# Three queues for the second half of x, a store split of 9 to 7, the general part placed first on two engines, and a warm-up in two parts

## The chip, the cores and the metric

The kernel runs on 1 core of one Trainium2 chip. A core has five engines that run their own instruction streams and meet only at semaphores: TensorE (PE) multiplies matrices, VectorE (DVE) and ScalarE (ACT) do elementwise work, GpSimd (POOL) does a little of it too, and SyncE (SP) issues most of the DMAs. ScalarE and GpSimd can issue DMAs as well. The metric is the time of one execution on the device in microseconds (us), the median of several runs; lower is better.

## The reference

x has 128 entries of 32 tokens with 512 features, in f32. Each entry has a LoRA index `itok_B_2_6` between 2 and 6. First comes a gated feed-forward layer with LoRA terms, then a layer with 2-bit weights on rows scaled by their largest value, and a residual sum:

```python
gate = x @ W_gate.T + SCALE * (x @ A_gate[idx].T) @ B_gate[idx].T     # F = 1376 columns
up   = x @ W_up.T   + SCALE * (x @ A_up[idx].T)   @ B_up[idx].T
act  = silu(gate) * up
down = act @ W_down.T + SCALE * (act @ A_down[idx].T) @ B_down[idx].T # back to 512
amax = clip(max(abs(down), axis=-1), 1e-5)
out  = x + (down / amax) @ (levels[weight_2bit]).T * (amax * weight_scale) + bias
```

## The kernel before

The entries are sorted by their LoRA index at the start (`make_plan`, VectorE and one TensorE product), and the places of the sorted entries are kept in SBUF (`plan`). If every group of 16 entries needs at most two different LoRAs, a flag is 1 and all five engines branch into their `wide_program`; otherwise they branch into their `general_program`. For these inputs the wide one runs. In every engine the branch is written as `if flag == 1: wide, else: general`, and so the wide code stands first in its instruction stream and the general code behind it. Whoever runs the first branch jumps over the second one at its end (the COMPARE_BRANCH rows of L715, L1110, L1526, L1884).

The wide program works on 8 tiles of 512 tokens (16 entries). Tile 0 is written out, tiles 1 to 7 are a loop on each engine, and then there is an ending. A product in f32 is done in three passes over numbers split in a high and a low part: ScalarE makes the high part by a conversion, VectorE the low part by a subtraction.

In a tile F is cut into 11 chunks (the first has 96 columns, and 32 columns of LoRA A beside them; the others have 128). For each chunk TensorE computes gate and up (12 matmuls each, L1711, in tile 0 for the first two chunks by token halves, L1721), adds the LoRA terms from t (L1753), and multiplies the product act into `pw_down` (L1784, four row blocks of 128 tokens) and into `pw_td` (L1773). When all chunks of a tile are through, td is copied, summed, masked and split (L983, L1343, L1346, L987, L1350), and L1794 (`wide_first_down`) closes the four row blocks. Each row block s is then scaled by the reciprocal of its largest value (`wide_scales` on VectorE, L1372 to L1379, and `wide_normalise` on ScalarE, L1017), transposed on TensorE (L1801), split (L1022 on ScalarE, L1384 on VectorE), multiplied by the 2-bit weights (L1809) and written out by VectorE (L1391). For tiles 0 to 6 all this lies between the chunks of the next tile; for the last tile it stands alone at the end, in an order written out by hand in each engine's `wide_program`.

The start: the weights arrive in chunks, and in tile 0 each chunk is loaded (`load_wgu`, L331; `load_wd`, L337), its high part converted (`split_hi_wgu`, L837), its low part subtracted (`split_lo_wgu`, L1119). SyncE and ScalarE load x's first half (8 entries, L321, `x_raw`) ahead of the branch. Behind it SyncE loads entries 0 to 2 of the second half (`x_more`) and ScalarE entries 3 to 7 (`FROM_ACT = 3`). ScalarE works strictly in its written order: the conversion of x's first half, its five loads, the conversion of the second half (L963), the loads of chunk 2 and of two W_down chunks, the LoRA B conversions, the conversion of chunk 2, and then t's four conversions (L978). TensorE warms up behind its branch with 24 matmuls of 256 columns that nobody reads, L1702, as soon as chunk 1 is split.

The end: SyncE stores entries 0 and 1 of each row block (`store_wide`, L383), ScalarE entries 2 and 3. Each store writes one entry (64 KB) to a place that a register holds; a register is loaded from `plan` by `entry_at` (L309), and `store_wide` loads the registers of its block before it waits for the block:

```python
def store_wide(eng, tile, s, entries=range(SUB_ENTRIES)):
    places = [entry_at(eng, wide_place(tile, SUB_ENTRIES * s + e)) for e in entries]
    eng.wait_ge(out_ready, WSUBS * tile + s + 1)
```

SyncE then waits until all stores have landed, leaves the branch, and all engines meet at an end barrier (L79 in the rows).

## Time and profile before

| | |
|---|---|
| median of 3 runs | 915.73 us (915.69 to 917.09) |
| profiled execution, its own time | 916.88 us |
| its span, first to last instruction | 914.9 us |
| TensorE matmuls, busy | 887.8 us, 97% of the span |
| VectorE, ScalarE, GpSimd busy | 350.2, 260.2, 83.1 us |
| mean granted clock of TensorE | 0.995 of full speed |
| DMA | 45.38 MB, 50 GB/s in the mean |

The span is shorter than the execution's own time by 1.98 us. A busy share is taken over the whole span; this kernel has stages with different limits, and the two ends of the run look unlike its middle. "Idle before" in a row is how long the engine stood before that instruction, and the name behind the arrow is what released it. Rows of a sequencer (SPq, ACTq, PEldq) are register, branch and DMA-issuing instructions, which are not counted as busy.

### The profile page before, as it was taken

The numbers are of one execution on the slowest core, as the hardware profiler recorded it, in microseconds if no ns is written. First come the engines' busy times: TensorE is split into PE (matmuls) and PEld (weight loads), VectorE is DVE, ScalarE is ACT, GpSimd is POOL, SyncE is SP. The second block draws the span as 40 slices with busy tenths as digits, with TensorE's granted clock in tenths as the row PEclk, the third lists the DMA queues.
The fourth block names the chain that finished last, engine by engine and source line by source line (L and its number), as shares of the span: only waits on it lengthen the run. The fifth ranks groups of instructions, "written<-read, shape, count | busy, mean of one in ns | idle before, by whom it ended". The sixth has DMA issues, their size and how long they took to land.

```text
span 914.9 us, 13762 instructions
## 1 busy us (share of the span) xinstructions
PE 887.8 (97%) x3978; PEld 718.3 (79%) x3978; DVE 350.2 (38%) x754; ACT 260.2 (28%) x448; POOL 83.1 (9%) x112
## 2 busy tenths in 40 slices
PE   4899999999999999999999999999999999999994
PEld 4788888888788888888878888888888888788873
DVE  3755264233442235323443224522264233542233
ACT  2533252212421125211342114311152222421111
POOL 0011003000030000310003100111003000201100
PEclk9999999999999999999999999999999999999998
DMA  4564110201112011110211111111111201210001
GB/s 121 169 195 114 39 56 25 56 24 33 50 32 67 12 44 50 41 46 11 56 52 38 35 29 43 50 47 35 29 42 42 55 23 32 62 30 23 11 15 49
DMA packets 45221, 45.38 MB, mean 50 GB/s; under 512 B 13168, under 2 KB 31728, under 8 KB 45168
## 3 DMA queue, kind: packets, MB, share of 16 engines
q1 hardware_dynamic: 42592, 41.65, 16.8%
q10 hardware_dynamic: 2512, 3.08, 1.1%
q14 instruction: 43, 0.35, 0.1%
q0 software_dynamic: 64, 0.13, 0.1%
q8 instruction: 10, 0.16, 0.1%
HBM read 36.44 MB, written 8.39 MB: 49 GB/s over the span
## 4 chain that ended last, share of the span: by engine, by line
PE 94%; DMA 1%; DVE 1%; ACT 1%; ACTq 0%; issue 0%; SPq 0%; DVEq 0%
PE pw_up L1711 26%; PE pw_gate L1711 24%; PE pw_down L1784 24%; PE ps_misc L1809 6%; PE pw_td L1773 4%; PE pw_down L1794 2%; PE pw_up L1753 2%; PE ps_misc L1711 2%; PE pw_gate L1753 2%; PE ps_misc L1801 1%; DMA rows<-w_gu 1%; DMA x_more<-x_feat 0%; DVE scales L1372 0%; DMA x_raw<-x_feat 0%; DMA plan_room<-places 0%
## 5 line engine op out<-in xcount | busy, mean ns | idle before, releaser
L1784 PE MATMUL pw_down<-wd,wact_split 128*128 128x512 f32 x960 | 232.5, 391 | 0.0
L1711 PE MATMUL pw_up<-wxs,wgu 128*128 128x512 f32 x948 | 229.4, 391 | 0.0
L1784 PEld LDWEIGHTS pw_down<-wd,wact_split 128*128 128x128 f32 x960 | 180.3, 188 | 44.4
L1711 PE MATMUL pw_gate<-wxs,wgu 128*128 128x512 f32 x864 | 212.5, 395 | 0.0
L1711 PEld LDWEIGHTS pw_up<-wxs,wgu 128*128 128x128 f32 x948 | 178.5, 188 | 38.5
L1711 PEld LDWEIGHTS pw_gate<-wxs,wgu 128*128 128x128 f32 x864 | 161.1, 189 | 33.4 <-DVE wgu L1119 0.4
L1358 DVE TENSOR_TENSOR wact_full<-pw_up,wact_full 128x512 f32<-128x512 f32 (+1 forms) x87 | 60.0, 690 | 295.1 <-PE pw_up L1753 292.8
L997 ACT ACTIVATE wact_full<-pw_gate 128x512 f32<-128x512 f32 (+1 forms) x80 | 47.7, 597 | 276.3 <-PE pw_gate L1753 276.3
L1009 ACT ACTIVATE wact_split<-wact_full 128x512 fp32r<-128x512 f32 x80 | 50.5, 631 | 69.9 <-DVE wact_full L1358 69.8
L1363 DVE TENSOR_TENSOR wact_split<-wact_full,wact_split 128x512 fp32r<-128x512 f32 x80 | 55.8, 697 | 26.3 <-ACT wact_split L1009 26.3
L800 POOL TENSOR_TENSOR rows<-rows,bias 128x512 f32<-128x512 f32 x28 | 35.8, 1288 | 220.8 <-DMA rows<-x_tok 219.6
L1809 PE MATMUL ps_misc<-wq,wdt_split 128*128 128x512 f32 x224 | 55.3, 389 | 0.0
L1773 PE MATMUL pw_td<-wact_split,wad_split 128*32 128x512 f32 (+1 forms) x160 | 50.4, 396 | 0.0
L777 POOL TENSOR_TENSOR wgu_first<-wa_raw,scales 128x64 fp32r<-128x64 f32 x28 | 8.6, 336 | 445.9 <-DMA wa_raw<-a_gu 445.9
L1809 PEld LDWEIGHTS ps_misc<-wq,wdt_split 128*128 128x128 f32 x224 | 42.1, 188 | 8.7
L1391 DVE SCALAR_TENSOR_TENSOR rows<-ps_misc,scales,rows 128x512 f32<-128x512 f32 x28 | 21.0, 751 | 71.8 <-PE ps_misc L1809 57.5
L972 ACT ACTIVATE wb_split<-low_room 64x256 fp32r<-64x256 f32 x40 | 16.8, 420 | 97.2 <-PE pw_up L1753 97.2
L1753 PE MATMUL pw_up<-wt_split,wb_split 96*128 96x512 f32 (+1 forms) x87 | 34.1, 392 | 0.0
L1384 DVE TENSOR_TENSOR wdt_split<-ps_misc,wdt_split 128x512 fp32r<-128x512 f32 x28 | 19.3, 689 | 37.5 <-ACT wdt_split L1022 37.5
L1753 PE MATMUL pw_gate<-wt_split,wb_split 96*128 96x512 f32 (+1 forms) x80 | 31.7, 397 | 1.9 <-DVE wt_split L1338 1.9
L972 ACT ACTIVATE wb_split<-wb_raw 64x256 fp32r<-64x256 f32 (+1 forms) x48 | 18.6, 404 | 46.4 <-PE pw_up L1753 46.0
L978 ACT ACTIVATE wt_split<-wact_full 32x512 fp32r<-32x512 f32 x32 | 20.1, 630 | 39.4 <-DVE wact_full L1333 38.8
(126 smaller groups left out, 668.0 us busy)
## 6 DMA issues: line engine op xcount, KB each, us to landing
out<-rows SPq DMA_DIRECT2D x120, 64.0 KB, 1.6
rows<-x_tok SPq DMA_DIRECT2D x112, 64.0 KB, 1.8
rows<-w_gu SPq DMA_DIRECT2D x8, 512.0 KB, 4.3
x_raw<-x_feat SPq DMA_DIRECT2D x60, 64.0 KB, 1.7
x_more<-x_feat SPq DMA_DIRECT2D x59, 64.0 KB, 1.8
wb_raw<-b_rows SPq DMA_DIRECT2D x32, 92.0 KB, 2.8
low_room<-b_rows SPq DMA_DIRECT2D x32, 80.0 KB, 2.5
rows<-w_down SPq DMA_DIRECT2D x9, 256.0 KB, 3.9
```

Source lines behind the costliest of these rows:

```text
L800: pool.tensor_tensor(wx_res[:, s % 2, :], wx_res[:, s % 2, :], bias[:, :], ALU.add).then_inc(residual_biased, 1)
L972: nc.scalar.activation(wb_split[0:2 * PAIR, f % 2, :, 0:WIDTHS[f]], wb_raw_chunk(f), ACT.Copy).then_inc(b_hi, 1)
L997: nc.scalar.activation(wact_full[0:w, f % 2, :], gate_bank(f)[0:w, :], ACT.Silu).then_inc(silu_done, 1)
L1009: nc.scalar.activation(wact(HI, f), wact_full[0:WIDTHS[f], f % 2, :], ACT.Copy).then_inc(act_hi, 1)
L1358: nc.vector.tensor_tensor(wact_full[0:w, f % 2, :], up_bank(f, first)[0:w, :], wact_full[0:w, f % 2, :], ALU.mult).then_inc(act_done, 1)
L1363: nc.vector.tensor_tensor(wact(LO, f), wact_full[0:WIDTHS[f], f % 2, :], wact(HI, f).bitcast(F32), ALU.subtract).then_inc(act_lo, 1)
L1391: nc.vector.scalar_tensor_tensor(wout[:, s, :], bank, ascale[:, s:s + 1], residual, ALU.mult, ALU.add).then_inc(out_ready, 1)
L1711: last = nc.tensor.matmul(bank, w, wxs[:, xp, k, :], start=(n == 0 and k == 0), stop=False, skip_group_check=(f == 0))
L1753: nc.tensor.matmul(bank[0:w, :], wb_split[0:STACK, f % 2, g, 0:w], wt_split[0:STACK, g, :], start=False, stop=True, skip_group_check=(f == ...
L1773: last = nc.tensor.matmul(pw_td[0:m, :], wad_split[0:w, f % 2, 0:m], wact(part, f), start=(f == 0 and part == HI), stop=(f == FC - 1 and p ...
L1784: last = nc.tensor.matmul(pw_down[:, s, :], wact(ap, f)[:, s * P:(s + 1) * P], wd[:, wp, f, :], start=(f == 1 and n == 0), stop=False)
L1809: last = nc.tensor.matmul(bank, dt[:, part, k, :], wq[:, k, :], start=(part == HI and k == 0), stop=(part == LO and k == KC - 1))
```

## The change

- x's second half: SyncE loads entries 0 to 2, ScalarE 3 to 5, GpSimd 6 and 7 at the head of its wide part, on a semaphore of its own. ScalarE's conversion of that half waits for both semaphores.
- ScalarE issues the load of weight chunk 2 ahead of the conversion of x's second half, and converts chunk 2 behind t's conversions.
- SyncE and TensorE test `flag == 0` and have the general part first, the wide part as the other branch. ScalarE, VectorE and GpSimd keep their order.
- TensorE's warm-up: 30 matmuls ahead of the branch, from when chunk 1's high part is there, into a bank that is free (`pw_td`), and 14 behind it in the place of 24.
- Last tile: td goes through its five steps in two halves of 256 tokens, and `wide_first_down` waits for the second half only ahead of block 2. VectorE has another order of scales, subtractions and outputs.
- Last stores: per block SyncE 4, 2, 1, 2 and ScalarE 0, 2, 3, 2, with all places read into registers beforehand.

```diff
+EARLY_WARM_UP = 30
+WARM_UP = 14
-WARM_UP = 24
+LAST_BY_SP = [range(0, 4), range(0, 2), range(0, 1), range(0, 2)]
+LAST_BY_ACT = [range(0), range(2, 4), range(1, 4), range(2, 4)]
+FROM_POOL = 6
...
+        def block_places(eng, tile, s, entries):
+            return [entry_at(eng, wide_place(tile, SUB_ENTRIES * s + e)) for e in entries]
+        def store_wide_at(eng, tile, s, entries, places):
             eng.wait_ge(out_ready, WSUBS * tile + s + 1)
...
# SyncE
-                for s in range(WSUBS):
-                    store_wide(sp, last, s, range(0, 2))
+                places = [block_places(sp, last, s, entries) for s, entries in enumerate(LAST_BY_SP)]
+                for s, entries in enumerate(LAST_BY_SP):
+                    store_wide_at(sp, last, s, entries, places[s])
...
-            with sp.If(flag == 1):
+            with sp.If(flag == 0):
+                general_program()
+            with sp.Else():
                 wide_program()
-            with sp.Else():
-                general_program()
# GpSimd, wide_program
+                for e in range(FROM_POOL, ENTRIES):
+                    load_x_entry(pool, wide_place(0, ENTRIES + e), x_more[:, e, :], pool_x_in)
                 wide_split_bd(0, first=True)
# ScalarE, wide_tile
                 if first:
-                    for e in range(FROM_ACT, ENTRIES):
+                    for e in range(FROM_ACT, FROM_POOL):
                         load_x_entry(act, wide_place(0, ENTRIES + e), x_more[:, e, :], x_more_in)
+                    load_wgu(act, 2)
                 wide_x_hi(tile, 1, first)
                 if first:
-                    load_wgu(act, 2)
                     load_wd(act, 0)
                     load_wd(act, 1)
                     wide_b_hi(tile, 0, first)
                     wide_b_hi(tile, 1, first)
-                    split_hi_wgu(2)
                     wide_t_hi(tile, 0)
                     wide_t_hi(tile, 1)
+                    split_hi_wgu(2)
                     split_hi_wd(0)
# ScalarE, ending
+                places = [block_places(act, last, s, entries) for s, entries in enumerate(LAST_BY_ACT)]
                 wide_act_hi(last, FC - 1, False)
-                wide_td_copy(last)
-                wide_td_hi(last)
+                act.wait_ge(td_done, FC * WTILES)
+                for half in range(2):
+                    nc.scalar.activation(td_low[:, token_half(half)], pw_td[PAIR:2 * PAIR, token_half(half)], ACT.Copy
+                                         ).then_inc(td_copied, 1)
+                for half in range(2):
+                    act.wait_ge(td_masked, WTILES + half)
+                    nc.scalar.activation(wact_first[FIRST_WIDTH:P, HI, token_half(half)],
+                                         td_full[:, token_half(half)], ACT.Copy).then_inc(td_hi, 1)
...
# VectorE, ending (td_sum, td_mask, td_lo: the three steps on one half)
                 wide_act_lo(last, FC - 1)
-                wide_td_mask(last)
-                wide_td_lo(last)
+                dve.wait_ge(mask_d_in, 16 * WTILES)
+                td_sum(0)
+                td_mask(0)
+                td_sum(1)
+                td_lo(0)
+                td_mask(1)
+                td_lo(1)
                 wide_scales(last, 0, pw_down)
                 wide_scales(last, 1, pw_down)
+                wide_scales(last, 2, pw_down)
                 wide_dt_lo(last, 0, last_bank[0], last_dt(0))
-                wide_scales(last, 2, pw_down)
+                wide_scales(last, 3, pw_down)
                 wide_dt_lo(last, 1, last_bank[1], last_dt(1))
-                wide_scales(last, 3, pw_down)
+                wide_dt_lo(last, 2, last_bank[2], last_dt(2))
                 output(0)
-                wide_dt_lo(last, 2, last_bank[2], last_dt(2))
+                wide_dt_lo(last, 3, last_bank[3], last_dt(3))
                 output(1)
-                wide_dt_lo(last, 3, last_bank[3], last_dt(3))
                 output(2)
                 output(3)
# TensorE
-            def wide_first_down(tile):
+            def wide_first_down(tile, by_halves=False):
                 pe.wait_ge(bd_ready, tile + 1)
-                pe.wait_ge(td_ready, tile + 1)
                 for s in range(WSUBS):
+                    if s == 0:
+                        pe.wait_ge(td_ready, tile + 1)
+                    elif by_halves and s == 2:
+                        pe.wait_ge(td_ready, tile + 2)
...
+            pe.wait_ge(wgu_hi, 2)
+            for _ in range(EARLY_WARM_UP):
+                nc.tensor.matmul(pw_td[:, 0:TILE], wgu_chunk(HI, 1)[:, 0, 0, :], wgu_chunk(HI, 1)[:, 0, :, :],
+                                 start=True, stop=True)
             flag = pair_flag(pe)
-            with pe.If(flag == 1):
+            with pe.If(flag == 0):
+                general_program()
+            with pe.Else():
                 wide_program()
-            with pe.Else():
-                general_program()
```

## Rows read from the trace of the kernel before

**Rows 1.** The page: busy us, share of the span and instructions of TensorE and others.

```profile
PE 887.8 (97%) x3978; PEld 718.3 (79%) x3978; DVE 350.2 (38%) x754; ACT 260.2 (28%) x448; POOL 83.1 (9%) x112
```

**Rows 2.** Busy time by stretch; PE, PEld, DVE, ACT, POOL, then granted clock, DMA share, GB/s.

```profile
33.00:37.00 4.00, 4.00 (x14) 3.18 (x14) 3.62 (x10) 2.65 (x5) 0.00 (x0) 0.69 0.62 155
```

**Rows 3.** Timeline, 0 to 30 us: start, duration, engine, line, operation, count [idle before <- releaser].

```profile
11.14 4.81 PE L1702 MATMUL ps_misc<-wgu 128*128 128x256 f32 x24 [4.85 <-DVE wgu L1119]
...
13.41 2.52 SPq L321 DMA_DIRECT2D x_more<-x_feat  x3
...
14.66 4.84 ACTq L321 DMA_DIRECT2D x_more<-x_feat  x5
...
15.78 0.64 PE L1721 MATMUL pw_gate<-wxs,wgu_first 128*128 128x256 f32 x4
...
17.45 1.78 SPq L362 DMA_DIRECT2D wb_raw<-b_rows  x4
...
22.49 1.06 ACT L963 ACTIVATE wxs<-x_more 128x1024 fp32r<-128x1024 f32 x1 [7.44 <-DMA x_more<-x_feat]
...
23.60 0.74 PE L1721 MATMUL pw_gate<-wxs,wgu_first 128*128 128x256 f32 x4 [1.90 <-ACT wxs L963]
...
27.83 1.06 ACT L837 ACTIVATE wgu<-rows 128x1024 fp32r<-128x1024 f32 x1 [3.30 <-DMA rows<-w_gu]
```

**Rows 4.** Timeline, 30 to 62 us.

```profile
31.45 1.22 DVE L1119 TENSOR_TENSOR wgu<-rows,wgu 128x1024 fp32r<-128x1024 f32 x1
...
31.48 0.47 PE L1753 MATMUL pw_gate<-wt_split,wb_split 96*96 96x512 f32 x1 [1.86 <-DVE wt_split L1338]
...
32.85 4.14 PE L1711 MATMUL pw_gate<-wxs,wgu 128*128 128x512 f32 x12
```

**Rows 5.** L675, SyncE's loop, 230 to 240 us: count, ns, first and last start.

```profile
L675 SPq COMPARE_BRANCH  x1: 58/58/58, 234.9 to 234.9; - x1
L675 SPq FUSED_REGOPS  x1: 78/78/78, 237.4 to 237.4; - x1
```

**Rows 6.** L715 and L79, SyncE's end of the branch and the end, from 900 us.

```profile
L715 SPq COMPARE_BRANCH  x1: 38/38/38, 911.9 to 911.9; - x1
...
L79 SPq DRAIN  x1: 58/58/58, 914.7 to 914.7; - x1
```

**Rows 7.** TensorE's loop and exit branches, and the timeline behind the loop branch.

```profile
L1866 PEldq COMPARE_BRANCH  x1: 254/254/254, 222.6 to 222.6; - x1
...
L1884 PEldq COMPARE_BRANCH  x1: 3976/3976/3976, 901.9 to 901.9; - x1
...
223.87 2.89 PE L1784 MATMUL pw_down<-wd,wact_split 128*128 128x512 f32 x12
```

**Rows 8.** Timeline, 880 to 915 us.

```profile
883.26 0.63 ACT L1009 ACTIVATE wact_split<-wact_full 128x512 fp32r<-128x512 f32 x1 [3.16 <-DVE wact_full L1358]
...
886.13 0.59 ACT L983 ACTIVATE td_room<-pw_td 32x512 f32<-32x512 f32 x1 [2.24 <-PE pw_td L1773]
...
889.69 2.97 PE L1794 MATMUL pw_down<-wd,wact_first 128*128 128x512 f32 x12 [0.85 <-DVE wact_first L1350]
...
894.77 2.12 PE L1809 MATMUL ps_misc<-wq,wxs 128*128 128x512 f32 x8 [0.56 <-DVE wxs L1384]
...
902.54 1.98 PE L1809 MATMUL pw_td<-wq,wxs 128*128 128x512 f32 x8
...
904.66 0.75 DVE L1391 SCALAR_TENSOR_TENSOR rows<-pw_td,scales,x_more 128x512 f32<-128x512 f32 x1 [1.07 <-PE pw_td L1809]
```

**Rows 9.** VectorE's groups by form: a 256-column operation, busy, mean ns.

```profile
L1310 DVE TENSOR_TENSOR wb_split<-low_room,wb_split 32x256 fp32r<-32x256 f32 x40 | 16.7, 418 | 1.2
```

**Rows 10.** L383 and L309 from 895 us: ns min/median/max, first and last start.

```profile
L383 SPq DMA_DIRECT2D out<-rows x8: 314/316/1892, 899.5 to 906.7; - x8
...
L383 ACTq DMA_DIRECT2D out<-rows x8: 321/365/1671, 901.6 to 910.3; - x8
...
L309 ACTq TENSOR_LOAD <-plan x8: 277/289/370, 900.3 to 909.1; - x8
```

More of the change, by code:

```diff
@@ L209, in build @@
         x_more_in = sem("x_more_in")
+        pool_x_in = sem("pool_x_in")
         first_a_in = sem("first_a_in")
@@ L379, in store_wide @@
         def store_wide(eng, tile, s, entries=range(SUB_ENTRIES)):
-            places = [entry_at(eng, wide_place(tile, SUB_ENTRIES * s + e)) for e in entries]
+            store_wide_at(eng, tile, s, entries, block_places(eng, tile, s, entries))
+        def block_places(eng, tile, s, entries):
+            return [entry_at(eng, wide_place(tile, SUB_ENTRIES * s + e)) for e in entries]
+        def store_wide_at(eng, tile, s, entries, places):
             eng.wait_ge(out_ready, WSUBS * tile + s + 1)
@@ L443, in build, with token_half @@
         last_bank = [ps_misc[:, :], pw_gate[:, :], pw_up[:, :], pw_td[:, :]]
+        def token_half(half):
+            return slice(half * TILE, (half + 1) * TILE)
         def last_dt(s):
@@ L959, in wide_x_hi @@
             def wide_x_hi(tile, half, first):
-                act.wait_ge(x_more_in if half else x_in, 16 * ENTRIES * (tile + 1))
+                if half == 0:
+                    act.wait_ge(x_in, 16 * ENTRIES * (tile + 1))
+                else:
+                    act.wait_ge(x_more_in, 16 * ENTRIES * tile + 16 * FROM_POOL)
+                if half == 1 and first:
+                    act.wait_ge(pool_x_in, 16 * (ENTRIES - FROM_POOL))
                 if not first:
@@ L1094, in wide_program @@
                 wide_dt_hi(last, 3, last_bank[3], last_dt(3))
-                for s in range(WSUBS):
-                    store_wide(act, last, s, range(2, SUB_ENTRIES))
+                for s, entries in enumerate(LAST_BY_ACT):
+                    if len(entries) > 0:
+                        store_wide_at(act, last, s, entries, places[s])
             act.dma_start(number_places, places).then_inc(index_in, 16)
@@ L1457, in output, with td_sum, td_mask, td_lo @@
                     wide_output(last, s, last_bank[s], x_late[s // 2][:, s % 2, :])
-                wide_act_lo(last, FC - 1)
-                wide_td_mask(last)
-                wide_td_lo(last)
+                def td_sum(half):
+                    dve.wait_ge(td_copied, WTILES + half)
+                    nc.vector.tensor_tensor(td_full[:, token_half(half)], pw_td[0:PAIR, token_half(half)],
+                                            td_low[:, token_half(half)], ALU.add).then_inc(td_summed, 1)
+                def td_mask(half):
+                    dve.wait_ge(td_summed, WTILES + half)
+                    nc.vector.tensor_tensor(td_full[:, token_half(half)], td_full[:, token_half(half)],
+                                            mask_d[:, token_half(half)], ALU.mult).then_inc(td_masked, 1)
+                def td_lo(half):
+                    dve.wait_ge(td_hi, WTILES + half)
+                    nc.vector.tensor_tensor(wact_first[FIRST_WIDTH:P, LO, token_half(half)],
+                                            td_full[:, token_half(half)],
+                                            wact_first[FIRST_WIDTH:P, HI, token_half(half)].bitcast(F32),
+                                            ALU.subtract).then_inc(td_ready, 1)
+                wide_act_lo(last, FC - 1)
+                dve.wait_ge(mask_d_in, 16 * WTILES)
[5 more added lines that the diff above has]
+                td_lo(1)
                 wide_scales(last, 0, pw_down)
                 wide_scales(last, 1, pw_down)
+                wide_scales(last, 2, pw_down)
                 wide_dt_lo(last, 0, last_bank[0], last_dt(0))
-                wide_scales(last, 2, pw_down)
+                wide_scales(last, 3, pw_down)
                 wide_dt_lo(last, 1, last_bank[1], last_dt(1))
-                wide_scales(last, 3, pw_down)
+                wide_dt_lo(last, 2, last_bank[2], last_dt(2))
                 output(0)
-                wide_dt_lo(last, 2, last_bank[2], last_dt(2))
+                wide_dt_lo(last, 3, last_bank[3], last_dt(3))
                 output(1)
-                wide_dt_lo(last, 3, last_bank[3], last_dt(3))
                 output(2)
@@ L1870, in wide_program @@
                 wide_down(last, FC - 1, False)
-                wide_first_down(last)
+                wide_first_down(last, by_halves=True)
                 wide_transposes(last, 0, last_bank[0])
```

## The prediction

> **What bounds the kernel now.** I began with the page's busy shares: TensorE is at work for 887.8 us, 97% of the span [rows 1]. The 27 us in which it is not are all that an edit can win that leaves the matmuls alone. The chain of waits puts them at the two ends of the run, and the timeline of the two ends says who holds them. None of the edits lies inside the loop over tiles 1 to 7, so the middle is taken as unchanged, and what is won in tile 0 is carried to the end, as TensorE has no gap there in which it could be lost.
>
> At the start the reader is to see three things. ScalarE sits idle for 7.44 us until x's second half is in SBUF (22.49), and TensorE waits 1.90 us for it behind the first half [rows 3]. TensorE then waits 1.86 us at L1753 for the LoRA factor t, because ScalarE sat for 3.30 us before 27.83 on chunk 2's load, with t's conversions queued behind it [rows 3, 4]. And the first twelve matmuls of chunk 2 take 4.14 us where twelve of the same shape take 2.89 later [rows 4, 7]: the granted clock of 33 to 37 us is 0.69, so for a part of it TensorE had only its 1.2 GHz level, after it had been idle twice [rows 2].
>
> At the end: VectorE writes the last block at 904.66 + 0.75 = 905.41 [rows 8], but SyncE sees the stores landed only at 911.9, and its next instruction comes at 914.7 [rows 6].
>
> **The change part by part.**
>
> *SyncE's jump, at the end.* SyncE's wide program is the first branch now and ends in a jump over the general one: 911.9 to 914.7, 2.7 us in which every other engine waits at the end [rows 6]. The jump back of SyncE's own loop has nearly that price, 234.9 to 237.4, 2.5 us [rows 5]. As the second branch the wide program runs on into the end. Bounds 0 and 2.7; I take the branch instruction's own 0.1 at most for what is left. Gain 2.6 us. The Trainium skill (Advanced Engine Details and Errata, Control Flow Timing) puts a compare-and-branch at about 108 ns; by that this term would be nothing and the sum 2.6 less. The two rows measure over twenty times that for a jump that is taken, so the sum goes by them.
>
> *SyncE's jump, at the start.* The same 2.5 to 2.7 us are now paid ahead of SyncE's first load of x's second half: all its issues from there on shift by 2.6, three x loads, the b rows (L362), the mask, the a_down rows and chunk 3.
>
> *x's second half.* Before, SyncE issues three entries (13.41 to 15.93) and ScalarE five (14.66 to 19.50); the last lands 3.0 us after its issue ended, at 22.49 [rows 3]. After, GpSimd issues two, the first thing in its branch, while the others are still at theirs; they hold nothing unless they land after 21.4. ScalarE's three end at about 17.4. SyncE's third ends at 15.9 + 2.6 = 18.5 and becomes the last. At ScalarE's price of before it lands at 21.5; with nothing beside it, sooner (no sooner than 18.5). Chunk 2's 512 KB now start on ScalarE's queue at 17.5, beside it, so I take 21.4. With the conversion of 1.06 TensorE could start the second half at 22.5 instead of 23.60. The Trainium skill (DMA: Bandwidth & Descriptors, Issuing engines are not separate DMA queues) says that loads issued by several engines run on the same 16 DMA engines and interleave, so that only issue time is saved; by it the third queue wins ScalarE's two issues, about 2 us, and no more, and this would again be near 22.5.
>
> *TensorE's jump and the warm-up in two parts.* Taken jumps on TensorE stand at 0.25 us (its loop) and 3.98 us (its exit over the general part) [rows 7]: those are the two ends. The jump at the start goes over the general part too, so I take 3.98. Its cover: thirty warm-up matmuls of 256 columns, from about 7.1 on, when chunk 1's upper half is ready (24 of them take 4.81 us now [rows 3], so 6.0 us, until 13.1); and TensorE's sequencer runs ahead of the array: the loop's branch at 222.6 stands behind the twelve L1784 matmuls that begin only at 223.87 [rows 7]. So the flag is read near 10 and the jump done near 14.9; fourteen more warm-ups at full clock are 1.7 us, and the first half starts at 16.6 instead of 15.78. It takes 5.9 us, to 22.5, just when x's second half is there. If the sequencer did not run ahead, the second half would start at 26, a loss of 2.4 us; if the jump cost 0.25, nothing is won, as x then holds. The price of this edit is thus 0.
>
> *Chunk 2's load and conversion.* Its load leaves the place behind x's conversion (22.5, there at 27.8) for 17.5, and t's four conversions come before its conversion. The second half lasts from 22.5 to 28.4. The b rows, issued until 19.2 + 2.6 = 21.8, are there up to 3.0 us later, 24.5 to 24.8; behind them stand some six operations in a row on ScalarE and VectorE for t, each 0.6 to 0.75 like the 512-column ones of rows 8, so t is ready at 28.9 and L1753 waits 0.5 instead of 1.86. Then ScalarE converts chunk 2 (1.06) and VectorE splits it (1.22 [rows 4]), no longer beside t but behind it: chunk 2 starts at about 31.3 instead of 32.85. Gain 1.5 us (bounds: 0 if the b rows come 1.5 later still, 3 if x lands at 19.9). With 0.5 and 1.2 us of idling in place of two gaps near 1.9 I expect no fall of the clock: 4.14 - 2.89, another 1.2 us (bounds 0 and 1.3). Together 2.7 us; the weight loads of the later chunks hang on the same splits and move along.
>
> *td in halves.* ScalarE's copy begins at 886.13 and TensorE can start L1794 at 889.69 [rows 8]: five steps of 512 columns one behind the other. A 256-column operation on VectorE is 0.42 us [rows 9], so the first half needs 2.3 us with the gaps, 888.4. TensorE's twelve matmuls before it run until about 888.7, so that is the new start: gain 1.0 us (bounds 0 and 1.0). The second half is ready by 889.7, and TensorE wants it after six matmuls, at 890.1.
>
> *VectorE's order in the tail.* The first and the fourth output block's matmuls start 7.77 us apart (894.77, 902.54 [rows 8]), because each subtraction waits behind a reduction. With the third block's scales ahead of the first subtraction TensorE is held by itself: three blocks of at most 2.0 (the last now takes 1.98) and two sets of transposes, estimated at a quarter of that by their columns, make 6.5. Gain 1.3 us (0 to 1.4).
>
> *Stores.* The entries' places are now read between the stores: eight register loads on ScalarE, two ahead of each pair of stores, 900.3 to 909.1 [rows 10]. ScalarE falls behind with every block; its last store goes out at 910.3, 4.9 us after the data, and is down 1.6 later [rows 6, 10]. One issue on either queue also took 1.89 and 1.67 us instead of 0.32 to 0.37 [rows 10]. After, all places are in registers before: seven reads on ScalarE (0.29 and as much again of register work) are 4 us, in the stretch ahead of its last conversion in which it now idles 3.16 us [rows 8] behind a wait that is also its own; at most 0.8 late, and TensorE reads that conversion two steps on. SyncE's nine lie in its wait for the first block. Each queue has two stores left behind the last block: the second goes out 0.8 us after the data and is down 1.6 to 1.9 later, 2.6 instead of 6.5. Gain 3.9 us; if an issue is stretched to 1.9 us again, 2.4.
>
> **The sum.** 2.6 + 2.7 + 1.0 + 1.3 + 3.9 = 11.5 us off the profiled execution, whose own time is 916.88 with 1.98 around the span of 914.9: span 903.4, time 905.4. The median shown is 915.73, 1.15 lower, and the profiled one lies inside the three runs' spread; on the median's scale it is 904.2. I predict 905.0.
>
> **The rivals.**
> 1. *The start wins nothing.* The two jumps are moved into the start, where SyncE's loads already end last, and the second half comes at 23.6 as before. For it: the last x load took 3.0 us to land, so loads slow each other. Against: chunk 2's load is 5 us earlier whatever x does. 905.4 + 2.7 = 908.1.
> 2. *A long issue remains among the stores*, because sixteen stores in a few microseconds are what stretches them: 905.4 + 1.5 = 906.9. Against: the median issue is 0.32 [rows 10].
> 3. *The change doesn't remove SyncE's last jump* (the second branch ends in one too): 905.4 + 2.6 = 908.0. Against: only the first branch has something to jump over.
> 4. *Slower: TensorE's loop fetches its code on every pass.* With the wide part behind the general one the loop's beginning may no longer be at hand when it jumps back. Its six taken jumps, 0.25 us and less now, would cost 3.98 like the exit's; uncovered that is 6 x 3.7 = 22.4 us and gives 927.8. From 11.5 / 6 = 1.9 us uncovered per pass the change loses. Against: the loop's body is the same, and the jump comes well ahead of the array [rows 7]. The Trainium skill (Runtime: NRT & Kernel Launch, Instruction fetch mechanics) says that a taken branch whose target is out of the window waits for a fetch; the cheap loop jump of before shows its target inside.
>
> **How the numbers follow.** Forecast 0.57 (own range 902.5 to 907.0); rival 1 0.20; rival 2 0.10; rival 3 0.05; rival 4 0.04, half of it slower; something unseen 0.04. Low end: the start at its best bounds gives 1.6 more, the median's scale 1.2: 902.5, with a little for the clock 902.0. High end: past each of the rivals 1 to 3 alone, not two of them in full: 909.0. That leaves under 2 in 10 out. A difference of 0.2% (1.8 us) is what a measurement of this kernel tells from none. All but rival 4 and the unseen are faster by more: 0.94; within 0.02; slower 0.04.
>
> **What would show it.** In the changed profile: SyncE's next instruction 0.1 us after the last landing; that landing 2.6 us after the last output; L1794's counterpart starting 2.5 us after the copy of td begins; output blocks 6.5 us from first to fourth; x's second half there at 21.4 with SyncE's third entry last; a gap of 2.6 us behind SyncE's first branch and up to 4 behind TensorE's, beside warm-ups; granted clock 1.0 from the first half on. The forecast is wrong if the time of a pass through TensorE's loop changes, if its first half starts after 18, or if SyncE still pauses at the end.

## The result, and the profile after

The changed kernel takes 911.69 us (median of 5 runs, 910.64 to 912.22). The kernel before, run beside it, takes 915.73 us (5 runs, 914.57 to 917.09). The ratio is 0.9951, with a 95% interval of 0.9941 to 0.9962: a gain of 4.0 us where 11 were forecast, and 2.7 us above the forecast's range. The profiled execution took 911.69 us with a span of 909.8, against 914.9 before.

Set term against term, the two traces say where the other 7 us went:

| term | forecast | before | after | gain |
|---|---|---|---|---|
| SyncE, last landing to its next step | 2.6 | 911.9 to 914.7 [rows 6] | 909.33 to 909.51 | 2.5 |
| start, up to the copy of td | 2.7 | 886.13 [rows 8] | 889.04 | -2.9 |
| td in halves, copy to L1794 / L1852 | 1.0 | 3.56 | 2.55 | 1.0 |
| first to fourth output block | 1.3 | 7.77 | 6.52 | 1.25 |
| end of last output to last landing | 3.9 | 6.5 | 3.3 | 3.2 |
| sum | 11.5 | | | 5.1 |

The sum of the last column is the difference of the two spans; the medians show 4.0, as the profiled execution of before lies 1.15 above its median. Four terms came out within 0.7 us. The start is the miss: 2.7 us were to be won there and 2.9 were lost, 5.6 us of the 6.4 that are missing. What lies between is untouched, as the branch of TensorE's loop in the changed kernel shows (name, operation, count, ns, first and last start):

```profile
L1924 PEldq COMPARE_BRANCH  x7: 76/207/247, 225.6 to 884.4; - x7
```

Six passes take 658.8 us; before they took 658.9, from 222.6 [rows 7] to 881.5.

TensorE's busy time is now this (the counterpart of [rows 1]):

```profile
PE 891.7 (98%) x3998; PEld 721.7 (79%) x3998; DVE 349.3 (38%) x757; ACT 260.3 (29%) x450; POOL 82.4 (9%) x114
```

It has 20 matmuls more (30 and 14 warm-ups for 24) and 3.9 us more of them, in a span that is 5.1 us shorter.

The end of the changed kernel, from its timeline, and then SyncE's last branch and the end barrier (the counterparts of [rows 6, 8, 10]):

```profile
889.04 0.64 ACT L1113 ACTIVATE td_room<-pw_td 32x256 f32<-32x256 f32 x2 [2.07 <-PE pw_td L1828]
...
891.59 2.91 PE L1852 MATMUL pw_down<-wd,wact_first 128*128 128x512 f32 x12
...
896.68 2.12 PE L1867 MATMUL ps_misc<-wq,wxs 128*128 128x512 f32 x8 [0.56 <-DVE wxs L1417]
...
903.20 1.99 PE L1867 MATMUL pw_td<-wq,wxs 128*128 128x512 f32 x8
...
903.70 3.69 ACTq L396 DMA_DIRECT2D out<-rows  x7
905.32 0.75 DVE L1424 SCALAR_TENSOR_TENSOR rows<-pw_td,scales,x_more 128x512 f32<-128x512 f32 x1 [1.07 <-PE pw_td L1867]
```

```profile
L734 SPq COMPARE_BRANCH  x1: 38/38/38, 909.3 to 909.3; - x1
...
L86 SPq DRAIN  x1: 13/13/13, 909.5 to 909.5; - x1
```

ScalarE's seven stores go out in 3.69 us, where eight took 9.0 from the first to the last [rows 10]; no issue is stretched (at most 402 ns on SyncE, 387 on ScalarE).

The start, from the same kernel's timeline (the counterparts of [rows 3, 4]):

```profile
15.57 2.90 ACTq L329 DMA_DIRECT2D x_more<-x_feat  x3
...
16.83 0.64 PE L1776 MATMUL pw_gate<-wxs,wgu_first 128*128 128x256 f32 x4
...
17.35 2.58 SPq L329 DMA_DIRECT2D x_more<-x_feat  x3
...
21.45 1.79 SPq L370 DMA_DIRECT2D wb_raw<-b_rows  x4
...
22.80 1.06 ACT L988 ACTIVATE wxs<-x_more 128x1024 fp32r<-128x1024 f32 x1 [6.83 <-DMA x_more<-x_feat]
22.80 0.89 ACTq L345 DMA_DIRECT2D rows<-w_down  x2
...
23.91 0.74 PE L1776 MATMUL pw_gate<-wxs,wgu_first 128*128 128x256 f32 x4 [1.16 <-ACT wxs L988]
24.20 0.32 SPq L384 DMA_DIRECT2D low_room<-pair_masks  x1
...
26.38 0.67 ACT L997 ACTIVATE wb_split<-wb_raw 64x192 fp32r<-64x192 f32 x2 [2.53 <-DMA wb_raw<-b_rows]
...
29.07 0.69 DVE L1366 TENSOR_TENSOR wact_full<-pw_gate,low_room 32x512 f32<-32x512 f32 x1 [1.57 <-DMA low_room<-pair_masks]
...
32.50 0.54 PE L1808 MATMUL pw_gate<-wt_split,wb_split 96*96 96x512 f32 x1 [2.58 <-DVE wt_split L1371]
...
34.78 5.25 PE L1766 MATMUL pw_gate<-wxs,wgu 128*128 128x512 f32 x12 [0.46 <-DVE wgu L1152]
```

Read it downward. SyncE's branch stands at 12.57, and its first load of x goes out at 17.35. So x's second half comes at 22.80, the b rows are converted at 26.38, and the mask by which VectorE multiplies t is there only at 29.07, 4.8 us after its issue. TensorE waits 2.58 us for t (1.86 before) and starts chunk 2 at 34.78 instead of 32.85. Then its clock is low (stretch, busy time and count of PE, PEld, DVE, ACT, POOL, granted clock, DMA share, GB/s):

```profile
30.00:33.00 3.00, 0.50 (x2) 0.41 (x3) 1.74 (x3) 2.90 (x5) 0.00 (x0) 0.96 0.00 0
33.00:36.00 3.00, 2.54 (x7) 1.53 (x6) 2.44 (x5) 1.77 (x4) 0.00 (x0) 0.50 0.00 0
36.00:39.00 3.00, 3.00 (x8) 2.32 (x8) 2.69 (x7) 2.61 (x5) 0.00 (x0) 0.50 0.67 199
39.00:42.00 3.00, 3.00 (x13) 2.39 (x13) 2.51 (x4) 1.44 (x3) 0.00 (x0) 0.90 0.94 269
```

A granted clock of 0.50 is TensorE's 1.2 GHz level: it had that from shortly before 33 to shortly after 39, after it had worked 0.50 us in the three before. The shortfall, 3 us times (1 - clock) summed over the rows, is 3.4 us; the same sum from 15 to 45 us is 1.7 in the kernel before.

### The profile page after: what moved, and what is told of

The parts are those of the page before. It is cut to its first block, busy times and chain, and to the rows that moved or that the text cites. A ratio compares the mean times of both kernels' runs of the same rounds, so it can differ in the third digit from the quotient of the medians.

```text
span 909.8 us, 13814 instructions
## 1 busy us (share of the span) xinstructions
PE 891.7 (98%) x3998; PEld 721.7 (79%) x3998; DVE 349.3 (38%) x757; ACT 260.3 (29%) x450; POOL 82.4 (9%) x114
## 4 chain that ended last, share of the span: by engine, by line
PE 95%; DVE 1%; SPq 1%; issue 1%; DMA 1%; ACT 1%; DVEq 0%
PE pw_up L1766 26%; PE pw_gate L1766 24%; PE pw_down L1839 24%; PE ps_misc L1867 6%; PE pw_td L1828 5%; PE pw_down L1852 2%; PE pw_up L1808 2%; PE ps_misc L1766 2%; PE pw_gate L1808 2%; PE ps_misc L1859 1%; DMA low_room<-pair_masks 1%; SPq L317 0%; SPq L329 0%; ACT wt_split L1003 0%; DMA plan_room<-places 0%
## 5 line engine op out<-in xcount | busy, mean ns | idle before, releaser
L1839 PE MATMUL pw_down<-wd,wact_split 128*128 128x512 f32 x960 | 232.5, 391 | 0.0
L1839 PEld LDWEIGHTS pw_down<-wd,wact_split 128*128 128x128 f32 x960 | 180.2, 188 | 44.5
```

The costliest lines, as they stand in the source:

```text
L1839: last = nc.tensor.matmul(pw_down[:, s, :], wact(ap, f)[:, s * P:(s + 1) * P], wd[:, wp, f, :], start=(f == 1 and n == 0), stop=False)
```

## The experiments

All ran in 5 rounds beside the kernel before, whose medians were 915.3 to 916.1. "Landing" below is the time from the end of the last output on VectorE to the last store's landing. "Lost to the clock" is the sum just described, from 15 to 45 us. Gains between two experiments are differences of medians. For kernels that ran in different rounds the ratios give up to 0.6 us less or 0.4 more, and as each ratio's interval reaches 0.9 to 1.5 us to either side, a smaller difference is not told from none by the times alone.

**The order of the branches (e1 to e4).** Three theories of the late start: A, TensorE's jump brings instruction fetches onto the DMA engines while x, b rows and mask load; B, SyncE's own jump makes its loads late; C, chunk 2's earlier load takes the DMA engines from the others.

```diff
 # e1: TensorE back to wide first; e2: SyncE; e3: both
-with pe.If(flag == 0): general_program()
-with pe.Else(): wide_program()
+with pe.If(flag == 1): wide_program()
+with pe.Else(): general_program()
 # e4: e3, and the wait for all stores behind SyncE's If/Else instead of in it
+sp.wait_ge(stored, 16 * WENTRIES * WTILES)
```

> The changed kernel with TensorE's branches back in the old order (wide first); SyncE still has the general part first. Theory A (TensorE's jump over the general part brings instruction fetches onto the DMA engines just when x, the b rows and the mask are on their way): x's first half converts at 14.0 instead of 14.9, SyncE's first load of x's second half goes out at 16.0 instead of 17.35, the mask lands near 25.5 instead of 29.0, chunk 2's first matmul starts near 32 instead of 34.8, time about 3 us under the changed kernel. Theory B (SyncE's own jump of 2.6 us makes its loads late, TensorE's is covered by the warm-up): chunk 2 still after 34, time within 0.7 us of the changed kernel. Theory C (chunk 2's earlier load takes the DMA engines from the others): as B.

> The changed kernel with SyncE's branches back in the old order; TensorE still has the general part first. Theory B: SyncE's loads 2.6 us or more earlier, the mask by 25, chunk 2 at 31.5 to 32, 2.5 to 3 us won at the start and 2.5 lost at the end (SyncE's jump is back there): within 0.7 us of the changed kernel. Theory A: x's first half still at 14.9, two fetches still fall on x's loads, chunk 2 at 33 or later, so 1 to 2 us slower than the changed kernel. Theory C: chunk 2 stays near 34, 2.5 us slower than the changed kernel.

> The changed kernel with both branches back in the old order. A and B together: both delays gone, chunk 2's first matmul at 30 to 31 with no long fall of the granted clock, the end 2.5 us longer by SyncE's jump: about 909.5. Theory C: chunk 2 near 34, 914.

> As e3, and SyncE's wait for all stores is written behind the branches (both need the same count), so that SyncE jumps while the last stores are on their way: the jump of 2.6 us lies beside a landing of 1.6 to 2.6 us, and the end is as short as in the changed kernel within 0.5 us. 2 to 2.5 us under e3, about 907, and under the changed kernel. If a jump with stores in flight waits for the same DMA engines, no more than 1 us under e3.

| | us | ratio (95%) | SyncE's first x load | copy of td | landing |
|---|---|---|---|---|---|
| changed kernel | 911.69 | 0.9951 (0.9941 to 0.9962) | 17.35 | 889.04 | 3.3 |
| e1, TensorE wide first | 912.99 | 0.9961 (0.9947 to 0.9974) | 17.84 | 888.06 | 5.5 |
| e2, SyncE wide first | 909.56 | 0.9929 (0.9916 to 0.9943) | 13.48 | 885.07 | 3.3 |
| e3, both wide first | 913.74 | 0.9973 (0.9961 to 0.9984) | 13.52 | 886.36 | 6.1 |
| e4, e3 with the wait behind | 911.71 | 0.9952 (0.9938 to 0.9965) | 13.48 | 886.17 | 6.1 |

B holds in its mechanism: SyncE's order alone (e2) starts chunk 2 at 31.68, 3.1 us sooner, loses 1.7 us to the clock instead of 3.4, and so brings the copy of td 4.0 us forward. With its 2.6 us at the end paid again, the time is 2.1 us lower, where B had expected it level. The changed place of SyncE's wide part thus costs more than it wins. e3 misses its 909.5 by 4 us, and e4, which is the expected 2.0 under e3, its 907: with both jumps gone from the start the copy of td is later than in e2, as TensorE waits 2.76 and 3.01 us for t there (1.04 in e2) and 3.4 us are lost to the clock. The bulk loads below say why. A does not hold at the start (e1's copy of td is only 1.0 us earlier), but the runs with TensorE's old order show something that no theory had: the stores land 2 to 3 us later. Its exit jump falls among them. e3's rows: the stores' issues and TensorE's branch, and then, of the DMA queues from 895 us on, the one of queue 8 (packets, MB, share of 16 engines):

```profile
L396 SPq DMA_DIRECT2D out<-rows x9: 314/315/1737, 898.7 to 904.7; - x9
...
L396 ACTq DMA_DIRECT2D out<-rows x7: 321/387/1832, 901.0 to 907.6; - x7
...
L1946 PEldq COMPARE_BRANCH  x2: 92/2048/4004, 11.7 to 900.3; - x2
```

```profile
q8 instruction: 2, 0.03, 1.0%
```

TensorE's exit branch takes 4.0 us from 900.3. Queue 8 moves two blocks of instructions: one beside the branch, from 901.26 to 902.90, and one behind it, from 905.05 to 906.72. The long issues begin beside a block (901.52, 901.58 and 905.26) and take 1.7 to 1.8 us, like those of [rows 10], which begin at 906.66 and 906.88 beside a block that starts at 906.61. In the changed kernel's last 20 us queue 8 has no packet. That TensorE's exit jump makes the issues long is shown by its order alone (e1 against the changed kernel, e3 against e2); that the blocks do it is read from the coincidence, and not every issue beside a block is long (those of 903.80 and 903.84 in the kernel before are not, beside its block of 903.09).

**Paying SyncE's jump while the stores land, and chunk 2's conversion (e5, e6).** e5 is e2 with the wait for the stores behind the branch, as in e4. e6 also puts the conversion back where it was:

```diff
 # e6
+split_hi_wgu(2)
 wide_t_hi(tile, 0)
 wide_t_hi(tile, 1)
-split_hi_wgu(2)
```

> SyncE has the wide part first again, TensorE the general part first (as in e2), and SyncE's wait for all stores stands behind its branch, so that its exit jump runs while the stores land. If the tail of e2 has 2.8 us of jump behind the last landing, all of it is covered by the landing of 3.3 us: about 2.5 us under e2, 907.0. If the jump hinders the last stores (their landing stretches from 3.3 to 5 or more), it stays near 909. Start as in e2: copy of td at 885.1.

> e5, and ScalarE converts chunk 2 behind the LoRA B conversions and ahead of t's four, as before the change. In e2 ScalarE idles 1.21 us ahead of t's first conversion (26.70), enough for the 1.06 us of chunk 2, and after t it spends the same 1.06 us while TensorE waits 1.12. Theory (the new place costs as much as it was to win): chunk 2's matmuls start 1.0 us earlier (30.6 instead of 31.7), 1.0 us under e5, 906. Rival (chunk 2 lands too late, or t is pushed back by the conversion): t 0.5 to 1 us later, nothing gained, equal to e5.

e5: 908.17 us (907.78 to 908.46), 0.9910 (0.9894 to 0.9925). e6: 906.46 us (906.22 to 906.85), 0.9894 (0.9879 to 0.9909), the lowest of all. e5 wins 1.4 over e2 instead of 2.5: the span ends 0.8 us behind the last landing, since the jump begins only behind SyncE's last store. e6 wins 1.7 over e5. In the traces chunk 2 starts 2.1 us sooner in e6, but 1.0 of that is there already when the first half starts (17.16 for 18.20): e5 ran its late warm-ups at 1.2 GHz, ahead of the edit and not by it. From the first half to chunk 2 e6 is 1.0 us shorter, and that is what the conversion's place is worth, as the expectation had it. ScalarE's rows in e6 (its lines are one lower than in the changed kernel) show why the conversion costs nothing ahead of t:

```profile
22.80 0.65 ACT L996 ACTIVATE wb_split<-wb_raw 64x192 fp32r<-64x192 f32 x2
23.83 1.06 ACT L855 ACTIVATE wgu<-rows 128x1024 fp32r<-128x1024 f32 x1 [0.38 <-DMA rows<-w_gu]
26.36 2.59 ACT L1002 ACTIVATE wt_split<-wact_full 32x512 fp32r<-32x512 f32 x4 [1.47 <-DVE wact_full L1365]
```

It fits in front of t's conversions with 1.47 us of idling left over; behind t, TensorE waits for it (1.11 us at chunk 2 in e5). In e6 chunk 2 starts at 30.32, and nothing is lost to the clock.

**The stores and the third queue (e7, e8).**

```diff
 # e7 (e5, stores of before)
-for s, entries in enumerate(LAST_BY_SP): store_wide_at(sp, last, s, entries, places[s])
+for s in range(WSUBS): store_wide(sp, last, s, range(0, 2))
 # ... and so on ScalarE, with range(2, 4)
 # e8 (e5, x by two queues)
-FROM_POOL = 6
+FROM_POOL = 8
```

> e5 with the stores of before: SyncE entries 0 and 1, ScalarE 2 and 3 of each block, places read between the stores. If reading the places ahead and the split 9 to 7 win the 3.3 us of the store term, the last landing comes 6.0 to 6.5 us after the last output again, 3 us over e5. If TensorE's exit jump (absent here) was what stretched the landings, the last landing comes 3.5 to 4.5 us after the last output, 0 to 1 us over e5.

> e5 with x's second half by two queues: SyncE 0 to 2, ScalarE 3 to 7, none by GpSimd. If the third queue wins issue time: ScalarE's five issues end some 2 us later, x's second half is converted near 22.5 instead of 20.7, TensorE's second half then starts near 23.5 instead of 22.4: 1 us over e5, plus up to 1 us of clock. If the DMA engines bound the landing whatever queue issues, x's second half stays within 0.5 us of 20.7 and the time within 0.3 us of e5.

e7: 910.29 us (909.33 to 911.02), 0.9935 (0.9921 to 0.9948), 2.1 over e5. Its landing is 6.1 us although TensorE's exit jump is gone, and no issue is long. ScalarE is late because it reads places in between:

```profile
L396 ACTq DMA_DIRECT2D out<-rows x8: 321/322/559, 898.8 to 906.2; - x8
...
L317 ACTq TENSOR_LOAD <-plan x8: 275/330/437, 897.4 to 904.6; - x8
```

With e3 and e2 this makes a square of landings, all with SyncE's old order: old stores and old jump 6.5 (before), new stores and old jump 6.1 (e3), old stores without the jump 6.1 (e7), both new 3.3 (e2, and the changed kernel too). Either edit alone wins 0.4, both 3.2. With SyncE's new order the new stores beside the old jump land at 5.5 (e1), 1.0 under before.

e8: 909.45 us (908.79 to 910.46), 0.9929 (0.9915 to 0.9942), 1.3 over e5. x's second half is converted at 23.34 instead of 21.96, as ScalarE's five issues take 5.19 us and the last of them goes out 2.0 us later (20.44 for 18.45). The time is what was expected of the third queue; one pair of traces is thin for the share of x, which varies by more than 1.4 us between kernels that issue it alike (below).

**What else is late in the changed kernel (e9 to e12).**

```diff
 # e9 (changed kernel): SyncE's three loads of x ahead of its branch
+for e in range(0, FROM_ACT):
+    load_x_entry(sp, wide_place(0, ENTRIES + e), x_more[:, e, :], x_more_in)
 flag = pair_flag(sp)
 # e10: e9, and chunk 2 converted ahead of t
 # e11 (changed kernel): the mask by ScalarE, behind its loads of x
+load_mask(act, 0, mask_gu, mask_gu_in)
 load_wgu(act, 2)
 # ... and on SyncE
-load_mask(sp, 0, mask_gu, mask_gu_in)
 # e12: e5, and chunk 2's load behind the conversion of x's second half again
```

> The changed kernel, but SyncE issues its three entries of x's second half ahead of its branch (valid for these inputs, which take the wide part). Its order of branches and the end stay as changed. Theory: the start is late because SyncE's jump costs its first load 3.9 us (13.48 to 17.35) and not 2.6. Then the three loads are out by 15.2, x's second half is converted near 21.5 instead of 22.8, the b rows are issued 2 us sooner (19.2 instead of 21.45), t is ready some 2 us sooner: 2 us under the changed kernel, 909.6. Rival: TensorE's jump or the shared DMA engines set the start; then b rows and mask land as late as before and the time stays at 911.5.

> e9, and ScalarE converts chunk 2 ahead of t's conversions. If the conversion's new place costs what it cost in e6 against e5 (1.7 us), 908; as t waits longer for its loads here than there, ScalarE has the room for it, so no loss is expected. With SyncE's jump away from the end (0.2 us behind the last landing, against 1.0 in e6) it can come near e6: 907 to 908.

> The changed kernel, but ScalarE issues t's mask right behind its three x loads, instead of SyncE behind the b rows. In the changed kernel VectorE waits 1.57 us for the mask (29.07). Theory (the mask, left out of the forecast's sum, holds t): the wait goes, t is ready 1.5 us sooner, 910. Rival (b rows hold t as much, or the mask was only late by one of its sixteen parts): t gains under 0.5 us, 911.5.

> e5, with chunk 2's load behind the conversion of x's second half again, as before the change. If chunk 2's 512 KB take DMA engines from x (both land at once in e5), x's second half is converted about 1 us sooner (21.0 instead of 22.0), chunk 2 lands near 27 and is converted behind t all the same: up to 0.8 us under e5, 907.4. If x's loads are held by their issue, x stays at 22, chunk 2's landing may then hold its own conversion: equal to e5 or up to 1 us over.

The theories of e9 to e11 missed. e9: 911.13 us, 0.9950 (0.9937 to 0.9964); e10: 910.59 us, 0.9939 (0.9925 to 0.9953); e11: 912.55 us, 0.9959 (0.9945 to 0.9972); e12: 907.89 us, 0.9913 (0.9899 to 0.9926). x came earlier in e9 (21.35), e10 (20.47) and e11 (21.47), and yet e9 is level with the changed kernel, as its rival said, e10 with its two edits 1.1 under it, and e11 0.9 over it. ScalarE's rows in e11:

```profile
21.47 1.06 ACT L987 ACTIVATE wxs<-x_more 128x1024 fp32r<-128x1024 f32 x1 [5.28 <-DMA x_more<-x_feat]
21.48 0.86 ACTq L345 DMA_DIRECT2D rows<-w_down  x2
29.13 0.67 ACT L996 ACTIVATE wb_split<-wb_raw 64x192 fp32r<-64x192 f32 x2 [6.60 <-DMA wb_raw<-b_rows]
```

As soon as x is there, ScalarE issues two W_down chunks, and the b rows, which SyncE issues from 21.45 on as in the changed kernel, come 2.75 us later than there, where W_down went out at 22.80. e12 is as fast as e5, and x comes at 22.04 for 21.96: chunk 2's load is in nobody's way there, and C falls for the loads of x.

The same stands in the runs with SyncE's old order, where the last of the b rows is issued at 18.8 to 19.2 in all of them. Where x came soon and W_down went out at 19.2 to 20.7 (e2, e3, e4), that load landed at 24.8 to 25.5; where W_down went out at 21.8 or later (e5 to e8, e12), at 22.2 to 22.9.

**The bulk loads (e13 to e16).**

```diff
 # e13 (changed kernel), e14 (e10), e15 (e13 with load_wgu(act, 2) there too)
-load_wd(act, 0)
-load_wd(act, 1)
 wide_b_hi(tile, 0, first)
 wide_b_hi(tile, 1, first)
+load_wd(act, 0)
+load_wd(act, 1)
 # e16: e6, SyncE's loads of x ahead of its branch, and
-WARM_UP = 14
+WARM_UP = 8
```

> The changed kernel, but ScalarE issues the two W_down loads (448 KB) behind the LoRA B conversions instead of ahead of them. If these loads hold the b rows and the mask on the DMA engines: b rows there 1 us sooner (25.4 instead of 26.4), the mask 2 us sooner (27), t ready near 30.5 instead of 32.5, some 2 us under the changed kernel. If the time of SyncE's issues is enough by itself: b rows at 26.4, the same time, or worse where W_down is late for its use.

> e10 (x's loads ahead of SyncE's branch, chunk 2 converted ahead of t), and the W_down loads behind the LoRA B conversions. If the bulk loads were what ate e9's and e10's gain: the b rows, issued until 21.9, land by 24.9 (28.3 in e10), t is no longer waited for beyond 1 us and the time is 906.5, 4 under e10. If the chunk 2 load or SyncE's own lateness holds them: at most 1 us under e10.

> e13, and chunk 2's load too behind the LoRA B conversions, so that x's second half, the b rows and the mask have the DMA engines to themselves. If chunk 2's 512 KB also hold x and the b rows: x's second half 0.5 to 1 us sooner (22), b rows by 24.5, and chunk 2 lands near 30 when t is just done: 1 us under e13. If not: chunk 2 lands too late and the time is 1 us over e13.

> e6 with SyncE's three loads of x's second half ahead of its branch and 8 late warm-up matmuls instead of 14. In e6 TensorE starts the first half at 17.2, 0.7 us after it is converted, and has no gap behind it. Theory (late warm-up and x are what is left at the start): first half 0.7 us sooner, x's second half 0.7 us sooner: 905.8. Rival: fewer warm-ups leave TensorE at its lower clock for a part of the first half: 1 us over e6.

e13: 908.78 us (908.59 to 909.99), 0.9926 (0.9912 to 0.9939). Two lines moved win 2.9 us over the changed kernel (2.3 by the ratios). e14: 907.43 us, 0.9910 (0.9895 to 0.9925), 3.2 under e10 (2.7 by the ratios). The DMA issues of the changed kernel from 16 to 32 us (queue, count, KB each, median us from issue to landing), and then those of e13:

```profile
wb_raw<-b_rows SPq DMA_DIRECT2D x4, 92.0 KB, 2.9
rows<-w_down ACTq DMA_DIRECT2D x1, 256.0 KB, 4.1
...
wad_raw<-a_down SPq DMA_DIRECT2D x2, 48.0 KB, 3.6
low_room<-pair_masks SPq DMA_DIRECT2D x1, 64.0 KB, 4.8
```

```profile
wb_raw<-b_rows SPq DMA_DIRECT2D x4, 92.0 KB, 3.0
rows<-w_down ACTq DMA_DIRECT2D x1, 256.0 KB, 5.4
...
wad_raw<-a_down SPq DMA_DIRECT2D x2, 48.0 KB, 1.9
low_room<-pair_masks SPq DMA_DIRECT2D x1, 64.0 KB, 1.9
```

The mask lands 1.9 us after its issue instead of 4.8, and the b rows, which were issued ahead of the W_down loads or just beside them, are as before. As x came late in e13's profiled execution, e15 below is the better witness: there x was converted at 21.30, W_down went out at 26.34, and the mask took 2.0. In e9, e10 and e11, where W_down goes out sooner, among the b rows' own issues, these took 4.4, 4.9 and 5.0; in e14, which differs from e10 in the place of W_down alone, 3.4. So the W_down loads hold back what SyncE issues beside and behind them. This is what the Trainium skill says (DMA: Bandwidth & Descriptors, Issuing engines are not separate DMA queues): loads issued by several engines run on the same 16 DMA engines and interleave.

The mask alone would not give 2.9 us. In e13's profiled execution x's second half came late (24.54; it varied from 20.5 to 24.5 over e9 to e13), chunk 2 starts only 0.7 us sooner than in the changed kernel (34.06), and yet the copy of td is 1.8 us sooner. The clock is the rest: the changed kernel loses 2.4 us to it behind chunk 2's start, e13 nothing. Of these 3.1 us 1.3 are given back: e13 is 2.5 us ahead at its first L1839 (41.47 for 44.00) and 1.9 at the second, with two short waits on the way that the changed kernel has not (0.28 at 41.00, 0.40 at 44.76). e13's rows:

```profile
30.00:33.00 3.00, 2.82 (x18) 2.08 (x17) 1.32 (x3) 2.93 (x5) 0.00 (x0) 1.00 0.05 19
33.00:36.00 3.00, 1.94 (x9) 1.62 (x10) 2.90 (x6) 1.38 (x4) 0.00 (x0) 1.00 0.13 12
36.00:39.00 3.00, 3.00 (x15) 2.47 (x14) 2.71 (x7) 2.97 (x6) 0.00 (x0) 1.00 0.85 212
```

TensorE has 2.82 us of work from 30 to 33, where it had 0.50, and keeps 2.4 GHz.

e15: 910.77 us, 0.9941 (0.9928 to 0.9955), 2 over e13: chunk 2's load, put behind the b rows too, is too late for its conversion (ScalarE waits for it until 31.49), TensorE waits 2.10 for t and 2.16 for chunk 2, and 3.4 us are lost to the clock. e16: 907.01 us (906.42 to 907.80), 0.9905 (0.9890 to 0.9921): no gain over e6. Its 8 late warm-ups and the first half run partly at the lower level, with 1.7 us lost to the clock between 15 and 21. That is what its rival said, but fewer warm-ups are not shown to be the cause: e5 and e9 lost the same 1.7 in the same place with 14.

## Why the prediction missed

**The step that failed is the start's sum of 2.7 us**, in three terms (1, 2 and 4). The first two make up the 3.5 us by which chunk 2 began later (34.78) than forecast (31.3):

1. *SyncE's jump was priced at 2.6 from the branch to the next instruction* [rows 5, 6]. That part came so: 12.57 to 15.16. But the first load goes out at 17.35, as SyncE stops once more for 1.5 us between two adjacent instructions of the first load, at 15.88. Queue 14 moves two blocks of instructions between 13 and 17 us in the changed kernel, the second fence, and none in e5:

```profile
L329 SPq MOVE x_more<-x_feat x1: 29/29/29, 15.8 to 15.8; - x1
L329 SPq DMA_DIRECT2D x_more<-x_feat x1: 346/346/346, 17.4 to 17.4; - x1
```

```profile
q14 instruction: 2, 0.02, 1.3%
```

   The Trainium skill (Runtime: NRT & Kernel Launch, Instruction fetch mechanics) says that a taken branch whose target is out of the window waits for a fetch of its code; the two blocks agree with that.

   Against 13.48 in e2, which only keeps SyncE's old order, the jump costs the first load 3.9 us. SyncE's third load of x is issued until 19.93 instead of 18.5 and lands 2.8 us later, about as forecast (2.9), so that x's second half is converted 1.4 us later (22.80 for 21.4).
2. *t was made to wait for the b rows only.* They landed 3.1 us behind their last issue, for the 3.0 of the forecast. The mask, listed among the shifted issues, had no term: issued behind them, it took 4.8 us beside the W_down loads, which ScalarE issues when x is converted. TensorE's wait for t was 2.58 instead of 0.5, the other 2.1 us: 1.57 of them are VectorE's wait for the mask, and the rest is mostly the chain of operations from the b rows to t, which took up to 0.5 longer than estimated. e13 and e15 show that the W_down loads made the mask late.
3. *Chunk 2's conversion was moved behind t to make t sooner.* Its distance to t was forecast rightly (2.4; 2.28 measured), so this term didn't fail, but the move was no gain: ahead of t the conversion lies in ScalarE's idle time, and that is worth 1.0 us (e6 against e5).
4. *The clock was to win 1.2 us and lost 1.1.* The forecast took it that two gaps near 1.9 us would go. One of 1.16 stayed and one grew to 2.58, and 3.4 us instead of 1.7 were lost to the clock: 2.4 instead of 1.3 of them behind chunk 2's start, and the others ahead of it, where chunk 2 waits for its own split and they cost nothing (from t to chunk 2 it is 2.28 in e13 too, at 2.4 GHz).

So the miss is 3.5 us at chunk 2's start and 2.3 of the clock behind it (1.2 not won, 1.1 lost). The traces bear this out: chunk 2 starts 1.93 us later than before, and TensorE's first product into `pw_down` is 3.04 later (44.00 for 40.96), 1.93 and 1.1. At the copy of td it is still 2.9, and the miss there 5.6.

**What came as forecast.** SyncE's end (2.5 for 2.6; by the Trainium skill's 108 ns for a compare-and-branch, in Advanced Engine Details and Errata, Control Flow Timing, it would have won nothing, and the measurement decides), td in halves (1.0), VectorE's order (1.25 for 1.3). TensorE's jump at the start took 3.95 us for 3.98, from 11.04, and outlasted the early warm-ups (until 13.41) by 1.6 us; the first half began at 16.83 for 16.6. No issue among the stores was long, so rival 2 falls, and the loop's pass kept its time, so rival 4 falls. Rival 3 falls by the 0.18 us at the end. Rival 1 named the right place, but held it for a zero; the start lost.

**What came right in size for half of its reason.** The stores won 3.2 for 3.9. The forecast put all of it down to the places read beforehand, and gave TensorE's order a price of 0 after looking at the start alone. The landings show that without TensorE's new order the new stores would have won 0.4 (e3) to 1.0 (e1): that 3.2 came all the same was luck. The last term was also over-sized by 0.65: the second store of a queue went out 1.0 us after the data and landed 2.2 later.

**What stays open.** Why TensorE's clock falls in some runs of this start and not in others: e13 keeps it through an idle time of 3.06 us ahead of the second half, e1 loses 1.7 us just behind one of 3.16. In e2 it fell behind a wait of 1.04 us and within one of 1.12, and in e14 it stood through one of 1.18; in e5, e9 and e16 it was low in the late warm-ups and the first half, behind idle times of 1.8 to 2.0 us, and in e12 and e14 it was not, behind 2.45 and 2.20. Why x's second half is converted at 21.30, 21.47, 22.80 and 24.54 in kernels that issue it alike (e15, e11, changed, e13) is open too, and with it how much of the 1.4 us above another execution would show.

## What to carry to other kernels

A far jump moved from the end of a program to its start costs there whatever loads stand behind it: put it where its engine waits anyway, by having that wait behind the branch (e5), rather than exchange one end for the other. When one engine's loads become late, ask what other queues issue in the time they now fall into, and put bulk loads behind the small ones that the next product needs; two moved lines were worth 2.3 to 2.9 us here. Sum a list of small loads up to the last that the consumer waits for, not the one that was last before.
